# Two-layer graph attention: GpSimd's product one step sooner in program order, and other PSUM banks for the second norm's transposes

### Which function is being tuned?

```python
h = maximum(_layernorm(x), 0);  x = x + _L0_gnn_ref(h, ..., adj)
h = maximum(_layernorm(x), 0);  x = x + _L1_gnn_ref(h, adj, ...)

def _L0_gnn_ref(seq_inputs, ...):
    q = _heads(seq_inputs @ Wq + bq); k = _heads(seq_inputs @ Wk + bk); v = _heads(seq_inputs @ Wv + bv)
    scores = einsum('bhqd,bhkd->bhqk', q, k) / sqrt(HEAD_SIZE)
    probs = softmax(scores + where(graph_mask, 0.0, NEG)[:, None], axis=-1)
    ctx = einsum('bhqk,bhkd->bhqd', probs, v)
    return ctx.transpose(0, 2, 1, 3).reshape(...) @ Wf + bf

def _L1_gnn_ref(feat_in, adj, ...):
    h = einsum('bnd,ade->bane', feat_in, W);  th = tanh(h)
    attn = einsum('bane,aeo->bano', th, w_src) + swapaxes(einsum('bane,aeo->bano', th, w_dst), 2, 3)
    attn = where(attn >= 0, attn, 0.2 * attn)
    attn = softmax(where(~adj[:, None], -999.0, attn), axis=-1)
    feat_out = elu(heads_to_features(einsum('banm,bame->bane', attn, h) + b))
    gate = sigmoid(feat_in @ H_w.T + H_b)
    return gate * feat_out + (1.0 - gate) * feat_in
```

### What was edited?

It does two things. GpSimd's half of `G` is issued in steps 5, 6, 8 and 10 instead of 5, 7, 9 and 11, and ahead of that step's third part of `X` where both fall in one step; its semaphore waits are the same. The transposes `E` take banks 2, 4 and 5 instead of 1, 2 and 4, so that the first two score tiles `S` (banks 0 and 1) no longer wait for a reader of `E`; the third transpose waits for the last neighbour mask of the pair before, and layer 1's products begin in bank 6 instead of 5, with the same rotation.

```diff
+LEAK_STEPS = (5, 6, 8, 10)
...
-    layer0 = [("A", c) for c in range(KC)] + PROJECTIONS + [("E", c) for c in range(KC)]
-    layer0 = [(x, four[n % 4]) for n, x in enumerate(layer0)]
+    layer0 = [("A", c) for c in range(KC)] + PROJECTIONS
+    layer0 = [(x, four[n % 4]) for n, x in enumerate(layer0)] + [(("E", 0), 2), (("E", 1), 4)]
...
-    layer1 = [(x, 5 + n % 3) for n, x in enumerate(layer1)]
+    layer1 = [(x, 5 + (n + 1) % 3) for n, x in enumerate(layer1)]
...
+    def norm_bank(c):
+
+        return bank[5] if c == 2 else bank_of("E", c)
...
             for c in range(KC):
-                if p0 is not None:
+                if c == 2 and due(p1 - 1, UNITS):
+                    pe.wait_ge(m_done.sem, m_done.upto(p1 - 1, UNITS))
+                if c < 2 and p0 is not None:
                     pe.wait_ge(*reader_done(p0, "E", c))
-                o = bank_of("E", c)
+                o = norm_bank(c)
...
+            if p1 is not None and s in LEAK_STEPS:
+                t = LEAK_STEPS.index(s)
+                pool.wait_ge(e_done.sem, e_done.upto(p1, 2))
+                pool.wait_ge(h1_done.sem, h1_done.upto(p1, t + 1))
+                if t >= 2:
+                    pool.wait_ge(x2_done.sem, x2_done.upto(p1, t - 1))
+                nc.gpsimd.tensor_tensor(G[:, t % 2, 1, :, 0:OD], h1[:, t, :, :],
+                                        e_leak[:, t, :].unsqueeze(2).broadcast_to([P, AH, OD]), ALU.mult).then_inc(g2_done.sem, 1)
             if p1 is not None and s - MIDDLE in FACTORS:
                 t = FACTORS.index(s - MIDDLE)
...
-            if p1 is not None and s in FACTORS:
-                t = FACTORS.index(s)
-                pool.wait_ge(e_done.sem, e_done.upto(p1, 2))
-                pool.wait_ge(h1_done.sem, h1_done.upto(p1, t + 1))
-                if t >= 2:
-                    pool.wait_ge(x2_done.sem, x2_done.upto(p1, t - 1))
-                nc.gpsimd.tensor_tensor(G[:, t % 2, 1, :, 0:OD], h1[:, t, :, :],
-                                        e_leak[:, t, :].unsqueeze(2).broadcast_to([P, AH, OD]), ALU.mult).then_inc(g2_done.sem, 1)
```

### Where does the old version spend its time?

How to read it: one execution, slowest core, us unless ns; L and a number is a source line. 1 busy time by engine, 2 the same in 40 slices (tenths; PEclk the granted TensorE clock), 3 DMA queues, 4 the chain that set the end, 5 groups by cost and what they waited for, 6 DMA issues and landing times.

```text
span 1670.0 us, 34951 instructions
## 1 busy us (share of the span) xinstructions
PE 1366.2 (82%) x11872; PEld 1104.2 (66%) x11920; DVE 1231.3 (74%) x3048; ACT 914.5 (55%) x2183; POOL 717.4 (43%) x799
## 2 busy tenths in 40 slices
PE   5697978979898797988979797897989879798753
PEld 4385866758576675857757585775857667586643
DVE  3337777878687787868768777786877778777867
ACT  4557374663737457373755737366473746637241
POOL 4023533535354363444535343353535436343444
PEclk9899998999999898999989999899999989899877
DMA  5000000101000010000101000010100001000000
GB/s 152 1 26 1 23 23 2 45 1 33 11 15 29 0 44 0 31 13 0 44 0 44 0 22 22 0 44 0 44 0 22 22 0 44 0 10 13 1 20 20
DMA packets 37645, 34.28 MB, mean 21 GB/s; under 512 B 18400, under 2 KB 37600, under 8 KB 37600
## 3 DMA queue, kind: packets, MB, share of 16 engines
q1 hardware_dynamic: 37600, 33.71, 6.6%
HBM read 21.12 MB, written 12.58 MB: 20 GB/s over the span
## 4 chain that ended last, share of the span: by engine, by line
issue 42%; POOL 24%; PE 18%; DVE 8%; ACT 6%; POOLq 1%; DMA 1%; SPq 0%; ACTq 0%; DVEq 0%
PE bank L342 3%; POOL part L957 3%; DVE Mp L596 3%; POOL X L1017 3%; PE bank L344 3%; PE bank L343 3%; POOL xb L992 3%; POOL G L1025 3%; POOL hy L1012 3%; ACT probs L889 2%; POOL h L986 2%; PE bank L415 2%; POOL h L963 2%; PE bank L446 2%; POOL G L1035 2%
## 5 line engine op out<-in xcount | busy, mean ns | idle before, releaser
L596 DVE SCALAR_TENSOR_TENSOR Mp<-bank,d_neg,adj_n 128x256 bf16<-128x256 f32 x768 | 317.4, 475 | 66.8 <-PE bank L362 65.1
L889 ACT ACTIVATE probs<-bank,nmax 128x256 f32<-128x256 f32 x384 | 177.2, 473 | 123.5 <-DVE nmax L717 122.4
L1017 POOL TENSOR_TENSOR X<-G,X 128x792 bf16<-128x792 f32 x64 | 109.3, 1707 | 311.1 <-ACT X L919 311.1
L446 PE MATMUL bank<-probsT,v_sb 128*64 128x256 f32 x768 | 119.1, 436 | 127.5 <-ACT probsT L910 127.5
L717 DVE TENSOR_REDUCE nmax<-bank 128x2 f32<-128x512 f32 x192 | 123.3, 684 | 101.8 <-PE bank L415 101.7
L393 PE MATMUL bank<-X,Mp 128*128 128x66 bf16 x4608 | 187.8, 201 | 2.1 <-DVE Mp L596 2.1
L393 PEld LDWEIGHTS bank<-X,Mp 128*128 128x128 bf16 x4608 | 180.8, 103 | 9.8 <-issue 3.9
L446 PEld LDWEIGHTS bank<-probsT,v_sb 128*64 128x64 f32 x768 | 52.3, 148 | 162.3 <-ACT probsT L910 80.4
L957 POOL TENSOR_TENSOR part<-part 128x198 f32<-128x198 f32 x128 | 75.7, 614 | 177.2 <-DVE part L617 177.2
L362 PE MATMUL bank<-sT,sel 128*128 128x256 bf16 x384 | 81.5, 297 | 63.5 <-DVE Mp L596 54.7
L415 PE MATMUL bank<-kT,qT 64*128 64x256 f32 x768 | 123.0, 444 | 0.0
(11 more groups left out here) (149 smaller groups left out, 3935.6 us busy)
## 6 DMA issues: line engine op xcount, KB each, us to landing
x_sb<-in_x SPq DMA_DIRECT2D x16, 768.0 KB, 4.7
out<-hy SPq DMA_DIRECT2D x32, 384.0 KB, 2.4
adj_u<-in_adj SPq DMA_DIRECT2D x16, 128.0 KB, 4.4
adjT_u<-in_adjT SPq DMA_DIRECT2D x16, 128.0 KB, 2.6
y<-in_Wq SPq DMA_DIRECT2D x1, 576.0 KB, 5.9
hr<-in_Wk SPq DMA_DIRECT2D x1, 576.0 KB, 9.8
hy<-in_Wv SPq DMA_DIRECT2D x1, 576.0 KB, 9.4
gl<-in_Wf SPq DMA_DIRECT2D x1, 576.0 KB, 10.3
```

The costliest lines, as they stand in the source:

```text
L446: last = nc.tensor.matmul(ctx[side * HD:(side + 1) * HD, g * NODES:(g + 1) * NODES], v_sb[:, 2 * g + k, head * HD:(head + 1) * HD], probsT ...
L596: last = nc.vector.scalar_tensor_tensor(Mp[:, n % 2, k, j, :], o[:, k * NODES:(k + 1) * NODES], d_neg[:, t, head + k:head + k + 1], adj_n[ ...
L889: nc.scalar.activation(probs[:, n % 4, q, :], o[:, q * NODES:(q + 1) * NODES], ACT.Exp, bias=nmax[:, n % 4, q:q + 1], accum_out=rsum[:, n ...
L1017: nc.gpsimd.tensor_tensor(X[:, t, 2, :, :, :].rearrange(f3), G[:, t % 2, :, :, :].rearrange(f3), X[:, t, 1, :, :, :].rearrange(f3), ALU.su ...
```

### What were the times without the change?

| | |
|---|---|
| median of 3 runs | 1670.59 us (1670.39 to 1672.33) |
| the profiled execution, its time and its span | 1671.81 us, 1670.0 us |
| busy: TensorE matmul, VectorE, ScalarE, GpSimd | 1366.2 us (82%), 1231.3 us (74%), 914.5 us (55%), 717.4 us (43%) |
| ScalarE's `X` part 0 (L925) waiting for GpSimd's `G` (L1025) | 92.5 us in 48 waits |
| TensorE's mask product (L407) waiting for VectorE's `hT_lo` (L706) | 28.7 us in 14 waits |
| TensorE's context (L446) waiting for ScalarE's `probsT` (L910) | 127.5 us in 65 waits |
| TensorE busy and granted clock, 775 to 806 us (slots) | 30.28 of 31 us, 1.00 |
| the same, 837 to 864 us (steps 7 to 13) | 18.52 of 27 us, 0.81 |

### Did it help?

The edit saved 1.5% of the run time.

| | before | after |
|---|---|---|
| median | 1671.46 us (1670.39 to 1673.56) | 1647.37 us (1643.27 to 1647.56) |
| ratio, 95% interval | | 0.9848 (0.983 to 0.9866) |
| span of the profiled execution | 1670.0 us | 1645.6 us |
| ScalarE waiting for GpSimd's product `G` | 92.5 us in 48 waits | not among its waits |
| ScalarE waiting for VectorE's copies into `G` | 7.2 us in 16 waits | 37.5 us in 32 waits |

What follows compares the result with a forecast made beforehand. It took each round to be bound by a chain of scores, maximum, exponentials, transposes, `probsT` and context. 1670.6 less 16 (`G` wait) less 2 (clock), banks zero, gave 1652 us, 1630 to 1667 in 8 cases of 10.

Steps and rivals of the forecast that it cites:

- The banks give nothing: TensorE's 2.15 us wait before the first scores goes; it waits about 1.7 us at the fourth `h` product instead: zero.
- The first moved tile is worth 1.1 us a round: Step 8's exponentials start 1.1 us sooner, out of ScalarE's 1.85 us wait for `G`; 16 us over 15 rounds.
- The two later tiles are covered and give nothing: ScalarE's same wait for `G` in a round's two later tiles is hidden by the maximum or VectorE's neighbour masks: zero.
- The clock returns about 2 us in all: Less idle before step 9's context product may spare a clock fall: up to 30 us in all, 2 us counted.
- the way to the other side: TensorE's moved gaps bring a clock fall to a full-speed stretch, about 2 us a round against 1.1: 1684 us; slower 0.08.

### Why was the forecast right, and which of its steps were not?

It forecast 1652 us, in 1630 to 1667, and 1647.37 us was measured. The direction and the size were right, and the cause named first is the cause: ScalarE's in-order wait for GpSimd's product `G`, which held up the exponentials. With GpSimd's product alone moved, the kernel took 1647.12 us; with the banks alone changed, 1669.66 us against 1672.66 us of the kernel before. But the sum, 16 us for one wait and 2 us for the clock (which gives 1652.6, told as 1652), came close in part by luck: the first wait was priced too high, two others were left out, and the clock gave nothing.

- **The banks give nothing: right.** The forecast said that TensorE would give back at the fourth `h` product what it gains at the first scores. TensorE's first `h` product started 1.6 us sooner in the round, the maximum did not, and the fourth `h` product waited 1.43 us for ScalarE's copy (1.7 was forecast) and started 9.1 us into the round as before. The 28.7 us of waits before the mask product went, and 19.1 us of waits came at the fourth `h` product.
- **The first moved tile is worth 1.1 us a round: too high.** The forecast took all of it from the wait of 1.85 us in step 8. The exponentials of step 8 came 0.7 us sooner. The forecast missed that GpSimd's first two products of a round now run in succession in step 5, beside VectorE's copies into `G`. One copy grew from 0.17 to 0.80 us, ScalarE's first tile started 0.6 us later and the exponentials of step 6 behind it 0.4 us later, and with them the maximum of step 8. The Trainium skill (SBUF — State Buffer, "Who interferes with whom") says that VectorE in a mode that uses both its ports and GpSimd exclude each other for a whole instruction; the copy agrees, 0.80 us against 0.17, as it ended 0.04 us after GpSimd's second product, while no run here separated the two products again.
- **The two later tiles are covered and give nothing: wrong.** The forecast held them to be covered by the maximum or by VectorE's neighbour masks. This was read from a round in which the clock had fallen before the maximum of step 10, so that TensorE was late: ScalarE waited 1.84 us for `G` there, and its exponentials then still waited 1.29 us for the maximum, so the first wait cost nothing. All 13 rounds of the kernel before, without the first and the last of its 15, had such a fall. At full clock the maximum comes in time and the wait is on the chain. At a granted clock of 1.00, with unused matmuls in TensorE's gaps, a round took 96.3 us with the product at its old place, 95.6 to 95.8 us with only the first of the three tiles moved and 94.5 us with all three. So the later tiles are worth 1.1 to 1.3 us a round, more than the first one's 0.7.
- **The clock returns about 2 us in all: the mechanism was half right, the sum not.** The forecast took the fall ahead of the context product of step 9 to be spared in a few rounds; that product was slow in only three of 13 rounds of before, and in the ten others the clock fell as it ended. In seven of 13 rounds of after, the fall near 40 us into the round was spared, and they took 94.4 to 95.9 us. But in eight rounds, two of these seven and the six others, the clock fell at 31 us, ahead of the context product of step 7, which had run at full clock in all 13 rounds of before. That is the way to the other side for which the forecast gave 1684 us. The six had two more falls, at 41 and 55 us, and took 99.7 to 100.1 us, longer than before. The mean of the 13 rounds was 99.0 us before and 97.2 us after. Measured from the undisturbed rounds, the clock cost 99.0 less 96.3, that is 2.7 us a round before, and 97.2 less 94.5, also 2.7 us, after. On average the clock gave nothing; the mean granted clock of the whole execution was 0.936 before and 0.932 after.

The main cause of the 24 us is thus the three waits for GpSimd taken away on ScalarE, 1.8 us a round at full clock, 27 us in 15 rounds; the parts ahead of and behind the rounds became 3 us longer. The clock's cost in the rounds is as large as before, only spread unevenly. The 96.3 us rests on the one round of before, with extra work in TensorE's gaps, in which the clock never fell. It is borne out by another variant with more such work, whose stretches at full clock reached the last `probsT` of the round after 51.3 to 51.4 us, against 51.2 in that round and 49.3 with all tiles moved; by these the three waits are worth up to 2.0 us a round, and the clock cost 2.5 us before against 2.7 after. The clock's part can be had as well: with eight unused matmuls in each of two gaps of the changed kernel, the falls at 31 and 41 us went, 11 of 13 rounds took 94.4 to 94.6 us, and it took 1615.94 us. In the kernel before the same matmuls gave 1665.05 us.

### What carries over to other kernels?

A wait that looks covered is covered by something: if that something is a stretch at half clock, the wait becomes real when the clock holds, so price it in a stretch at full clock too. On an in-order engine, ask of every wait what stands behind it in its program and when that could have started; this gave the gain of the product and the zero of the banks. Look at round lengths and at the granted clock of each round before trusting one round: a mean of 97.2 us here is made of rounds of 94.5, 95.8 and 99.9.

### What did the hardware show unexpectedly?

The same idle gap can leave the clock at full or at half. Two successive rounds of the changed kernel agree to 0.02 us up to the context product of step 7, with the same 2.79 us of idle time ahead of it:

```profile
536.07 1.08 PE L451 MATMUL bank<-probsT,v_sb 128*64 128x256 f32 x8 [2.79 <-ACT probsT L917]
```

```profile
630.54 1.98 PE L451 MATMUL bank<-probsT,v_sb 128*64 128x256 f32 x8 [2.79 <-ACT probsT L917]
```

In the first the eight matmuls ran at 2.4 GHz and took 1.08 us, in the second at 1.2 GHz and 1.98 us. The kernel before shows the same: its context product of step 9 comes after 3.9 us of idle time in every round, and it took 1.97 or 1.98 us in three of the 13 rounds and 1.08 or 1.09 in the ten others, as here:

```profile
647.52 1.08 PE L446 MATMUL bank<-probsT,v_sb 128*64 128x256 f32 x8 [3.91 <-ACT probsT L910]
```

In these ten the clock fell about when that product ended. The length of one gap does not decide it here, so a slow product after 3.91 us of idle time and a fast one after 2.37, from which the forecast argued, do not prove a bound between them. The Trainium skill (TensorE: Matmul & The Clock Gate, "What's actually happening") says that the gate's view of activity runs freely and does not start anew with a kernel; equal gaps with unequal outcomes agree with that.

A tiny copy of VectorE beside an instruction of GpSimd can last as long as that. In the kernel before, the copy of 128x12 numbers into `G` took 0.17 or 0.18 us in 49 of 64 cases and 1.66 or 1.67 us in the 15 others. In these it is the copy of the fourth tile, beside which GpSimd computes the third part of `X` of an earlier one; here it ended 0.03 us after that:

```profile
855.78 1.78 POOL L1017 TENSOR_TENSOR X<-G,X 128x792 bf16<-128x792 f32 x1 [7.47 <-ACT X L919]
```

```profile
855.92 1.67 DVE L773 COPY G<-e_out 128x12 f32<-128x12 f32 x1
```

Filling gaps can also move a fall instead of sparing it. With 28 unused matmuls a round in the kernel before, the fall near 40 us was gone, others appeared 3, 57 and 71 us into the round, and the time was the same, 1672.19 us, although the mean clock rose from 0.936 to 0.955. Why the falls moved there is not shown.
